# Weight planes of two thresholds stacked in 64 rows each, with one product a plane, and p·V in plain float32

## What was changed

A part is now half as large in distinct values: 64 rows of 512, loaded twice, into the upper and the lower 64 partitions. A plane compares the upper copy with one threshold and the lower copy with the next (bias, slope and bound come from a column per partition), so 15 thresholds make 8 planes, and a round has six half parts: 48 planes instead of 45. The limbs stand in one 128 x 128 matrix for each pair, high limbs in 64 output columns and low limbs in the other 64, so a plane takes one product instead of two. The sum has the high limbs in its upper 64 rows and the low limbs in its lower; four products with a folding matrix of 64 columns add the two and turn the result, in place of four transposes. The steps that come once a part (load, maxima, scale, turn, copy, store) come six times a round instead of three, the load in two transfers each. ScalarE makes 24 of the 48 planes of a round (before: 15 of 45 beside the indexer, 25 of 45 in the attention).

In the attention the turned probabilities are copied out once, unsplit, and the values are weighed in one plain float32 product of 256 columns for the first 128 keys, in place of three fp32r passes; the split of V, done once before the indexer, is gone. The turns of the parts move to other places in the order, in the units behind the transposes of the same unit. The mask is the 0/1 result of one comparison, and the identity that brings it in carries the factor -1e30.

```diff
-    STEPS = len(NF4_STEPS)
-    PARTS = 3
+    PAIRS = (len(NF4_STEPS) + 1) // 2
+    PARTS = 6
     W = D
-    PLANES = PARTS * STEPS
-    RING = 5
+    PLANES = PARTS * PAIRS
+    RING = 6
+    ROWS = (slice(0, 64), slice(64, P))
...
-        self.limbs, self.sides = sb("limbs", [P, self.STEPS, 2, P], FP16), sb("sides", [P, self.STEPS])
-        self.scaled, self.turned_w = sb("scaled", [P, self.W]), sb("turned", [P, self.W])
-        self.amax, self.factor = sb("amax", [P, nb]), sb("factor", [P, self.PARTS, nb])
-        self.safe, self.inv = sb("safe", [P, nb]), sb("inv", [P, nb])
+        self.limbs, self.fold = sb("limbs", [P, self.PAIRS, P], FP16), sb("fold", [P, QB])
+        self.bias, self.steep, self.bound = sb("bias", [P, self.PAIRS]), sb("steep", [P, self.PAIRS]), sb("bound", [P, self.PAIRS])
+        self.base = sb("base", [P, 3])
+        self.scaled, self.turned_w = sb("scaled", [P, self.W]), sb("turned", [P, 2, self.W // 2])
+        self.amax = sb("amax", [P, self.PARTS, nb])
...
     def vector_tables(self, dve):
 
         made = self.c.sem("dq_limbs")
-        for s in range(self.STEPS):
-            for i, limb in enumerate((self.high[s], self.low[s])):
-                self.c.nc.vector.tensor_scalar(self.limbs[:, s, i, :], self.c.ident[:, :], float(limb), None, ALU.mult
-                                               ).then_inc(made, 1)
+        for rows, at in enumerate(self.ROWS):
+            one = self.c.ident[at, at]
+            self.c.nc.vector.tensor_scalar(self.fold[at, :], one, 1.0 / NF_SCALE, None, ALU.mult).then_inc(made, 1)
+            for j in range(self.PAIRS):
+                s = self.step(j, rows)
+                for limb, cols in ((self.high, self.ROWS[0]), (self.low, self.ROWS[1])):
+                    value = float(limb[s]) if s is not None else 0.0
+                    self.c.nc.vector.tensor_scalar(self.limbs[at, j, cols], one, value, None, ALU.mult).then_inc(made, 1)
+
+
+BESIDE_INDEXER = tuple(range(0, Dequant.PAIRS, 2))
+BESIDE_PRODUCTS = tuple(range(Dequant.PAIRS))
+BESIDE_UNITS = (0, 4)
...
+    def fetch(self, act, i, p):
+
+        dq = self.dq
+        rows = dq.ROWS[p % 2]
+        src = dq.c.ins["nf"][rows, bass.ds(self.whole(i, p) * dq.W, dq.W)]
+        for copy in dq.ROWS:
+            act.dma_start(dq.v[copy, p, :], src).then_inc(dq.loaded[p], 16)
...
     def scalar_planes(self, act, i, planes):
         dq = self.dq
         for k in planes:
-            p, s = divmod(k, dq.STEPS)
+            p, j = divmod(k, dq.PAIRS)
             if not self.on_act(k):
                 continue
-            if self.act_upto[k] == self.act_upto[p * dq.STEPS]:
+            if self.act_upto[k] == self.act_upto[p * dq.PAIRS]:
                 act.wait_ge(dq.v_ready, self.part(i, p) + 2)
             act.wait_ge(dq.a_used, self.a_count(i, k) + 1)
             dq.c.nc.scalar.activation(dq.plane_a[:, self.a_slot(k), :], dq.v[:, p, :], ACT.Sign,
-                                      bias=dq.sides[:, s:s + 1], scale=dq.side[s][0]).then_inc(dq.a_ready, 1)
+                                      bias=dq.bias[:, j:j + 1], scale=dq.steep[:, j:j + 1]).then_inc(dq.a_ready, 1)
...
     def scalar_copy(self, act, i, p):
         dq = self.dq
         act.wait_ge(dq.turned, self.part(i, p) + 2)
-        act.wait_ge(dq.stored, self.part(i, p) * 16 + 16)
-        dq.c.nc.scalar.activation(dq.turned_w[:, :], dq.c.bank(self.banks[p]), ACT.Copy).then_inc(dq.copied, 1)
+        act.wait_ge(dq.stored[p % 2], (i + self.first) * (16 * dq.PARTS // 2) + (16 * (p // 2) + 16))
+        dq.c.nc.scalar.activation(dq.turned_w[:, p % 2, :], dq.c.bank(self.banks[p])[:, 0:dq.W // 2], ACT.Copy
+                                  ).then_inc(dq.copied, 1)
 
     def store(self, act, i, p):
         dq = self.dq
-        act.wait_ge(dq.copied, self.part(i, p) + 2)
-        act.dma_start(dq.c.wt[bass.ds(self.part(i, p), 1), :, :].rearrange("o p n -> (o p) n"), dq.turned_w[:, :]
-                      ).then_inc(dq.stored, 16)
+        act.wait_ge(dq.copied, self.part(i, p) + 3)
+        halves = dq.c.wt[bass.ds(self.whole(i, p), 1), :, :].rearrange("o p (b h r) -> (o p) b h r", h=2, r=QB)
+        act.dma_start(halves[:, :, p % 2, :], dq.turned_w[:, p % 2, :].rearrange("p (b r) -> p b r", r=QB)
+                      ).then_inc(dq.stored[p % 2], 16)
...
+        dve.wait_ge(dq.loaded[p], i * 32 + (self.first * 32 + 32))
+        nc.vector.tensor_reduce(dq.amax[:, p, :], self.blocks(dq.v[:, p, :]), AX_X, ALU.max, apply_absolute_value=True
                                 ).then_inc(dq.prepared, 1)
-        dve.wait_ge(dq.prepared, n * 4 + 1)
-        nc.vector.tensor_scalar(dq.safe[:, :], dq.amax[:, :], 1e-37, None, ALU.max).then_inc(dq.prepared, 1)
-        nc.vector.tensor_scalar(dq.factor[:, p, :], dq.amax[:, :], 1.0 / NF_SCALE, None, ALU.mult).then_inc(dq.prepared, 1)
-        dve.wait_ge(dq.prepared, n * 4 + 3)
-        dve.wait_ge(dq.v_ready, n + 1)
-        nc.vector.reciprocal(dq.inv[:, :], dq.safe[:, :]).then_inc(dq.prepared, 1)
+        dve.wait_ge(dq.prepared, n * 3 + 1)
+        nc.vector.tensor_scalar(dq.safe[:, :], dq.amax[:, p, :], 1e-37, None, ALU.max).then_inc(dq.prepared, 1)
+        dve.wait_ge(dq.prepared, n * 3 + 2)
+        at_least(dve, dq.v_ready, n)
+        nc.vector.reciprocal(dq.inv[:, p % 2, :], dq.safe[:, :]).then_inc(dq.prepared, 1)
...
-            dq.c.nc.vector.tensor_scalar(dq.plane_d[:, self.d_slot(k), :], dq.v[:, p, :], float(NF4_BOUNDS[s]), 2.0,
+            dq.c.nc.vector.tensor_scalar(dq.plane_d[:, self.d_slot(k), :], dq.v[:, p, :], dq.bound[:, j:j + 1], 2.0,
                                          ALU.is_gt, ALU.mult).then_inc(dq.d_ready, 1)
...
-                                            float(dq.units[0] * NF_SCALE + signs), self.wide(dq.factor[:, p, :]),
+                                            dq.base[:, base:base + 1], self.wide(dq.amax[:, p, :]),
                                             ALU.add, ALU.mult).then_inc(dq.w_ready, 1)
...
-            pe.matmul(out, dq.limbs[:, s, 0, :], plane, start=s == 0, stop=False)
-            pe.matmul(out, dq.limbs[:, s, 1, :], plane, start=False, stop=last_step
-                      ).then_inc(dq.summed if last_step else used, 1)
+            last_pair = j == dq.PAIRS - 1
+            pe.matmul(dq.c.bank(self.banks[p]), dq.limbs[:, j, :], plane, start=j == 0, stop=last_pair
+                      ).then_inc(dq.summed if last_pair else used, 1)
 
     def tensor_turn(self, pe, i, p):
 
         dq = self.dq
         pe.wait_ge(dq.w_ready, self.part(i, p) + 1)
+        used = dq.a_used if self.on_act((p + 1) * dq.PAIRS - 1) else dq.d_used
         for b in range(KT):
-            cols = slice(b * P, (b + 1) * P)
-            last = pe.transpose(dq.c.bank(self.banks[p])[:, cols], dq.scaled[:, cols], dq.c.ident[:, :])
+            last = pe.matmul(dq.c.bank(self.banks[p])[:, b * QB:(b + 1) * QB], dq.scaled[:, b * P:(b + 1) * P],
+                             dq.fold[:, :], start=True, stop=True)
             if b == 0:
-                last.then_inc(dq.d_used, 1)
+                last.then_inc(used, 1)
         last.then_inc(dq.turned, 1)
...
-        nc.vector.tensor_tensor(same[:, :, :], score[:, :, :], work[:, :, :], ALU.is_equal).then_inc(self.compared, 1)
-        dve.wait_ge(self.compared, 1)
         dve.wait_ge(self.masked, 2)
-        nc.vector.tensor_scalar(c.mask[:, :, P:], same[:, :, :], NEG, None, ALU.mult).then_inc(self.compared, 1)
+        nc.vector.tensor_tensor(c.mask[:, :, P:], score[:, :, :], work[:, :, :], ALU.is_equal).then_inc(self.compared, 1)
...
-        beside = Beside(c.dequant, 0, lambda k: k % c.dequant.STEPS % 3 == 0, 0, (7, 6, 7))
-
-        edges = (0, 8, 15, 23, 30, 38, 45, 45, 45)
-        planes_at = lambda slot: range(edges[slot], edges[slot + 1])
+        beside = Beside(c.dequant, 0, lambda k: k % Dequant.PAIRS in BESIDE_INDEXER, 0, (7, 6) * 3, lambda p: 0)
+
+        planes_of = lambda p: range(p * Dequant.PAIRS, (p + 1) * Dequant.PAIRS)
...
-                            beside.tensor_planes(pe, i, planes_at(2 * e - 1))
+                            beside.tensor_planes(pe, i, planes_of(2 * e - 1))
+                            beside.tensor_turn(pe, i, 2 * e - 2)
                         if not (last and e == 3):
                             head(i * 4 + (e + 5), 1 - e % 2)
+                        if e < 3:
+                            beside.tensor_planes(pe, i, planes_of(2 * e))
                         if e:
-                            beside.tensor_turn(pe, i, e - 1)
-                        beside.tensor_planes(pe, i, planes_at(2 * e))
+                            beside.tensor_turn(pe, i, 2 * e - 1)
                         score_of(i * 4 + (e + 4), e % 2)
...
-        p0h, p0l, p1 = sb("p0h", [P, 2, 2, S], F32R), sb("p0l", [P, 2, 2, S], F32R), sb("p1", [P, 2, 2, P])
+        turned_p = sb("turned_p", [P, 2, 2 * (S + P)])
+        p0 = lambda s, h: turned_p[:, s, h * S:(h + 1) * S]
```

(115 more changed lines are left out.)

164 lines of the change are left out of this document (89 added, 75 removed).

## The computation

```python
iw = hidden @ idx_weights_w * IDX_H ** (-0.5)
idx_scores = einsum('bqn,bnqk->bqk', iw, relu(einsum('bqnd,bkd->bnqk', iq, ik))) * IDX_D ** (-0.5)
_, topk_idx = top_k(where(causal, idx_scores, -inf), TOPK)
...
attn = softmax(where(mask[:, None], scores, -inf), axis=-1)
out = einsum('bhqk,bhkd->bqhd', attn, v).reshape(b, s, H * VD) @ o_w

def nf4_quant_dequant(w):                       # w1, w2: 1376 x 512; w3: 512 x 1376
    flat = w.reshape(-1, 64)
    absmax = max(abs(flat), axis=1, keepdims=True)
    normalized = flat / where(absmax == 0, 1.0, absmax)
    idx = searchsorted((NF4_CODE[:-1] + NF4_CODE[1:]) * 0.5, normalized)
    return (NF4_CODE[idx] * absmax).reshape(w.shape)
```

## Baseline

| | before |
|---|---|
| median of 3 | 2522.3 us |
| the profiled execution | 2524.36 us (span 2522.4) |
| TensorE (PE) busy | 2343.1 us, 93% |
| VectorE (DVE) busy | 1526.5 us, 61% |
| ScalarE (ACT) busy | 1205.0 us, 48% |
| GpSimd (POOL) busy | 877.7 us, 35% |
| mean granted TensorE clock | 0.976 of full |
| indexer rounds, about | 126 to 234 us of the span |
| attention groups, about | 240 to 905 us of the span |

### Profiler output for the unedited kernel

How to read it: one execution, slowest core, us unless ns; L and a number is a source line. 1 busy time by engine, 2 the same in 40 slices (tenths; PEclk the granted TensorE clock), 3 DMA queues, 4 the chain that set the end, 5 groups by cost and what they waited for, 6 DMA issues and landing times. The chain is left out here.

```text
span 2522.4 us, 38313 instructions
## 1 busy us (share of the span) xinstructions
PE 2343.1 (93%) x13466; PEld 1946.4 (77%) x13466; DVE 1526.5 (61%) x2964; ACT 1205.0 (48%) x2535; POOL 877.7 (35%) x1024
## 2 busy tenths in 40 slices
PE   6897789899999988997999999999999999998999
PEld 4665467666766667886898988889898988987887
DVE  7666866777667765334666566666666566666421
ACT  2553656666666633223554545445454545443311
POOL 2321743454435510040534435253534435221000
PEclk8899999999999999998999999999999999998999
DMA  3122121111011113011010010101010010001200
GB/s 107 39 67 77 67 63 56 51 59 47 21 59 51 34 51 100 1 35 42 9 39 14 1 43 9 43 9 43 9 39 13 1 43 10 9 20 53 75 17 17
DMA packets 63537, 97.40 MB, mean 39 GB/s; under 512 B 6906, under 2 KB 35322, under 8 KB 61818
## 3 DMA queue, kind: packets, MB, share of 16 engines
q1 hardware_dynamic: 53562, 77.19, 9.4%
q10 hardware_dynamic: 9792, 17.83, 2.2%
HBM read 83.20 MB, written 15.99 MB: 39 GB/s over the span
## 5 line engine op out<-in xcount | busy, mean ns | idle before, releaser
L2279 POOL TENSOR_SCALAR a_prob<-a_prob,a_rec 128x768 f32<-128x768 f32 x256 | 233.8, 913 | 586.1 <-DVE a_rec L2549 586.1
L2443 ACT ACTIVATE a_ph<-psum 128x768 fp32r<-128x768 f32 x256 | 207.9, 812 | 431.5 <-PE psum L2320 431.5
L2554 DVE TENSOR_TENSOR a_pl<-psum,a_ph 128x768 fp32r<-128x768 f32 x256 | 244.8, 956 | 117.3 <-ACT a_ph L2443 116.9
L2543 DVE TENSOR_REDUCE a_nmax<-psum 128x1 f32<-128x768 f32 x256 | 244.3, 954 | 55.2 <-PE psum L87 53.8
L87 PE MATMUL psum<-a_ph,a_vh 128*128 128x256 f32 x768 | 235.9, 307 | 10.3 <-DVE a_ol L2560 9.4
L2436 ACT ACTIVATE a_prob<-psum,a_nmax 128x768 f32<-128x768 f32 x256 | 229.9, 898 | 17.7 <-DVE a_nmax L2543 17.5
L87 PE MATMUL psum<-a_ph,a_vl 128*128 128x256 f32 x768 | 218.1, 284 | 0.0
L87 PE MATMUL psum<-a_pl,a_vh 128*128 128x256 f32 x768 | 218.1, 284 | 0.0
L2320 PE MATMUL psum<-ident,a_prob 128*128 128x128 f32 x1536 | 211.7, 274 | 5.1 <-DVE a_pl L2554 2.8
L2320 PEld LDWEIGHTS psum<-ident,a_prob 128*128 128x128 f32 x1536 | 179.1, 141 | 22.7 <-issue 9.9
L87 PE MATMUL psum<-a_kh,a_qh 128*128 128x384 f32 x512 | 173.7, 339 | 1.4 <-DVE a_ql L2568 1.4
(11 more groups left out here) (302 smaller groups left out, 6391.2 us busy)
## 6 DMA issues: line engine op xcount, KB each, us to landing
a_raw<-in_group SPq DMA_DIRECT2D x8, 2048.0 KB, 9.9
a_raw<-in_group SPq DMA_DIRECT2D x8, 1536.0 KB, 7.6
g_wl<-dequantised SPq DMA_DIRECT2D x22, 512.0 KB, 3.5
dq_v<-in_nf ACTq DMA_DIRECT2D x35, 256.0 KB, 2.7
dequantised<-dq_turned ACTq DMA_DIRECT2D x33, 256.0 KB, 2.1
a_raw_o<-in_wo SPq DMA_DIRECT2D x16, 512.0 KB, 3.6
ix_raw<-in_idx_wq SPq DMA_DIRECT2D x16, 256.0 KB, 2.7
g_wl<-dequantised SPq DMA_DIRECT2D x44, 48.0 KB, 2.6
```

The source lines that it names most:

```text
L2279: nc.gpsimd.tensor_scalar(prob[:, v % 2, :], prob[:, v % 2, :], rec[:, v % 2:v % 2 + 1], 1.0, ALU.mult, ALU.mult).then_inc(normed, 1)
L2443: nc.scalar.activation(key_tiles(ph[:, (v // 2) % 2, :, (v % 2) * P:(v % 2 + 1) * P]), turned_banks, ACT.Copy).then_inc(pt_hi, 1)
L2543: nc.vector.tensor_reduce(nmax[:, s:s + 1], c.psum[:, 2 * s:2 * s + 2, 0:HK], mybir.AxisListType.XY, ALU.max, negate=True).then_inc(maxed, 1)
L2554: nc.vector.tensor_tensor(key_tiles(pl[:, m, :, cols]), turned_banks, f32(key_tiles(ph[:, m, :, cols])), ALU.subtract).then_inc(pt_lo, 1)
```

## Expected

TensorE was taken to bound the kernel where the change acts. 17 us beside the indexer, 45 in the groups and 1 from the selection and V's split summed to -63 us: 2459 us, range 2443 to 2482.

## On the chip

Run time went up by 0.59%.

The changed kernel takes 2536.68 us (median of four, 2535.52 to 2540.63) against 2521.57 us before: ratio 1.0059, 95% interval 1.0044 to 1.0074. It is 15 us slower where 63 us less were forecast. The profiled execution took 2536.35 us, span 2534.4.

What follows compares the result with a forecast made beforehand.

Steps and rivals of the forecast that it cites:

- 79 us net: TensorE's order, removed less added work: net 7.7 us a round beside the indexer and about 7 in a group.
- 62 of those reach the end: Whole kernel: 17 us beside the indexer and 45 in the groups (6 for each of seven, 3 for the first).
- TensorE bounds the kernel where the change acts: Indexer, units, queries: TensorE busy 106.8 of 108.0, 34.9 of 37.7, 30.9 of 34.7 us; VectorE and ScalarE 50 to 76%.
- what leaves TensorE's order shortens the time until the next engine fills up: Indexer, units and queries: work removed from TensorE saves time until another engine is full; not all of it reaches the end.
- The 9.0 us of products removed a round: Each round: 90 plane products, one every 0.21 to 0.22 us, become 48, 9.0 us less.
- The term for it, the folding products: Each round on TensorE: twelve more folding products than transposes, at 0.11 us each, add 1.3 us.
- its unlikely way to a slower time: Eleven rounds: twelve loads, six stores hold up ScalarE, TensorE waits over 8 us a round, about 2545 us; slower 0.03.
- ScalarE's plane at 0.72 us: Beside the indexer: ScalarE makes nine more planes a round, 0.72 us each.
- Beside the indexer 17 us were counted: Three rounds beside the indexer: 17 of 23 us reach the end, as ScalarE's planes and VectorE near TensorE's shortened time.
- The queries of the first group hide behind the top-k: First head group: its queries hide behind the top-k, so it saves 3 us where each of seven others saves 6.
- The wait at the first units: In a group: the first unit waits for its exponentials and normalising whatever the fill is; no size given.
- The weighing of the values: Attention: three fp32r passes a head become one plain product of 256 columns, about 0.45 to 0.5 us; nothing to 1.3 a group.

## Afterwards

### Why the prediction was wrong

**The main cause: work taken off TensorE is worth little more than a third of its length here, and what came along with it costs more than that.** The prediction took 99 us of plane products away, counted 79 us net of what the change adds on TensorE, and let 62 of those reach the end, nearly four fifths. With every plane product issued twice in the changed kernel, 114 us of TensorE work, the time rose by only 42 us, 37%; at that share the 99 us are worth 37 (an estimate; the share was measured with the change's other costs in place). Against that stand three things the change brought along, each undone alone: the folding product in place of four transposes 23.5 us, the half parts' loads issued as two of 64 rows 14.9 us, the slope read from a column 7.8 us; all three undone together 35.8 us, since some hide behind others. Undoing the fold alone gives a kernel 0.34% faster than before, undoing the second load alone one that equals it (ratio 1.0000): either of the two makes up for the whole loss of 15 us. With all three undone the kernel is 0.83% (21 us) faster than before. By subtraction 16 to 21 us are missing (37 or 42 less the 21); as savings don't add up here, that figure is rough, and its causes stay open. Not undone, and not tried one by one, are the six scalings and preparations a round for three, the six stores in small pieces (0.60 us each to issue, 0.35 before), VectorE's longer planes, the order of the work, and the clock (0.96 of full in the attention with the three undone, 1.00 before).

**"TensorE bounds the kernel where the change acts" was the step that failed first.** The prediction went on: what leaves TensorE's order shortens the time until the next engine fills up. This was read from busy shares (30.9 of 34.7 us in the queries). In the query stage of a group TensorE got half the plane work, 3 us less, and the stage took 25.65 us before and 25.65 to 26.5 after; with the plane products doubled it took 25.9 to 26.1. So a chain of others sets this stage. With a cheaper plane on ScalarE it fell to 24.7 to 25.5 us, which shows ScalarE's planes in that chain (three after four of the queries now, two after most before); the rotation on VectorE and GpSimd and the copies between them are read from the waits and weren't tried.

**The 9.0 us of products removed a round was right in amount:** over four groups the plane products took 76.5 us of TensorE's time before (from start to next start) and 42.7 after, 8.4 a group.

**The fold was mis-sized.** The term for it, the folding products, was counted as twelve more products of 0.11 us, 1.3 us a round. Four folds take 0.94 us a half part against 0.46 us for four transposes a part: 6 x 0.94 - 3 x 0.46 = 4.3 us a round, 33 us more than counted over eleven rounds; put back to transposes alone it gave 23.5. In the units (24 planes of two products before, 26 of one after: -4.7 us; two more turns and the fold: +2.8; p·V: +1.0) little is left, and the stage went from 35.2 to 34.7 us.

**The loads were named and left out of the sum.** The prediction had them only as its unlikely way to a slower time: transfers in ScalarE's order hold up its planes and cost 8 us a round, 2545 us. The mechanism is there, but it isn't the whole of the slower time: halving the number of loads gave back 14.9 us over eleven rounds. That the 2545 us lie near the 2536.68 measured is luck: the rest of the slower time came from the fold and from the small worth of the products. Before, three loads and three stores a round took 3 x 0.34 + 3 x 0.35 = 2.1 us of ScalarE's sequencer; after, twelve loads and six stores 12 x 0.56 + 6 x 0.60 = 10.3 us. Beside the indexer ScalarE stood 15.0 of 108 us because its sequencer was issuing. With one load a half part (6 x 0.34 us) that wait was gone, the last rectification of the indexer's scores on ScalarE, which ends that stage, came 8.0 us earlier, and the kernel was 14.9 us faster. No wait of TensorE names a load: it shows as ScalarE's "issue", an idle time which a list of what TensorE waits for doesn't hold.

**The operand columns were missed.** The prediction took ScalarE's plane at 0.72 us (a mean) from a kernel in which its slope was a constant. With the slope in a column the median is 804 ns against 709; VectorE's plane went from 418 to 479 ns (bound in a column) and its scaling from 691 to 743. On ScalarE this is worth 7.8 us, by the run with a constant slope. The page "ScalarE: Activation LUTs" of the Trainium skill, in the section "What ACT_TABLE_LOAD costs", says that each pointer operand (a column with one value a partition) adds about 93 ns; the trace agrees, with 95.

**Beside the indexer 17 us were counted and none came.** The last rectification starts 1.6 us later. With doubled plane products (31 us of work) it starts 20.8 us later still, so TensorE's work did count; what the change added took the gain back. Undone alone, the second load brings the start forward by 8.0 us, the fold by 2.3, the slope's column by 1.4; all three together by 12.5, to 226.2 us, 10.9 ahead of before where 17 were counted. VectorE is then busy 98 of 108 us, which makes it the likely next limit there; that wasn't tried.

**"The queries of the first group hide behind the top-k" failed.** Before, its query loop took 38.4 us and ended at 289 us, 6 us ahead of the mask. After, it took 52.7 us and ended at 300 us, 3.5 us behind the mask, and the first scores came 6.7 us later (303.4 against 296.7). Two causes show. One is the clock: TensorE was granted 0.73 of it in the loop instead of 0.96. Waiting for ScalarE's planes doesn't explain that by itself, since TensorE waited as long a query before, with the clock at 1.00; the loop before had two products a plane between such waits:

```profile
262.44 0.39 PE L579 MATMUL psum<-dq_plane_a,dq_limbs 128*128 128x512 f16 x1 [1.74 <-ACT dq_plane_a L485]
```

With the idle time filled by products that nothing reads the clock was 0.90 and the scores came 3.4 us earlier; of the whole time that run gained 2 us, within its interval. The other is the turn of the first half part, which the change put in the middle of the loop: it waits for a scaling that stands behind the ninth round of the top-k on VectorE. With the idle time filled, 10.7 of the 11.1 us by which the loop was still longer than before lay in the two queries around that turn. So once the clock is back it is the turn's place, not ScalarE's third plane after a query, that holds the loop. Moving it wasn't tried.

**The wait at the first units grew instead of staying.** From the end of the queries to the first transposes of a unit it takes 12.5 to 13.5 us instead of 11.4, and 12.3 to 13.7 even with the three things undone. Half part one is scaled, and four planes instead of three are made, on VectorE ahead of the maxima of the first unit; the fill on TensorE is half as long. This is read from the traces; moving those instructions wasn't tried.

**The weighing of the values was sized right.** It was counted as nothing to 1.3 us a group; put into the kernel before alone, it left the time as it was (ratio 0.9999). In the changed kernel it wasn't undone.

### What to carry to other kernels

- Before halving the work of the busiest engine, see in each stage what it would wait for if it were faster. 89% busy beside three engines at 50 to 75% that feed it in turn is no proof; doubling the same instructions and seeing how much of their length the time rises by (here 42 of 114 us) is a cheap test.
- Price everything that is multiplied with a cut: here a plain float32 product for a transpose (23.5 us), two transfers for one on an engine that also computes (14.9 us), a column for a constant (7.8 us), 35.8 us together, ate nearly all that half the products gave.
- When transfers are issued from a computing engine, add their issue times to that engine's order, and look for idle time put down to "issue"; where a tile can be filled by one transfer of all rows, do that.
- Where an engine works in program order, check what an instruction moved into its loop waits for: here, with the loop's other idle time filled, the turn waited 6.5 us in the first group's queries and took back what was gained ahead of it.

### What the runs showed of the hardware

- While ScalarE's sequencer issues a run of transfers (four in 2.54 us), the engine stands once its queued activations are done. A transfer of 128 rows took 0.34 us to issue, one of 64 rows, with half the bytes, 0.56; a store of a half part, in pieces of 256 bytes, 0.60 against 0.35 for one of a whole part.
- A plain float32 product cost the same with 64 columns as with 128: the folding products step by 0.94 us / 4 = 0.235 us, those of 128 columns by 0.22. Each has two entries, with a weight load of 190 to 192 ns beside each. The page "FP8 and Floating Point Precision" of the Trainium skill, under "TensorE Precision Notes", says that true float32 takes four passes. The 128 columns agree: a float16 product of 512 columns steps by 0.215 us. For 64 columns the same reckoning, an estimate (4 x 64 / 512 x 0.215 us), gives 0.108 us; the measurement is twice that and decides.
- A ScalarE operation with a second operand column was 95 ns longer (709 to 804), a VectorE compare with one column 61 ns longer (418 to 479).
- In a loop with idle time of 1.8 us in most steps of 7 us TensorE was granted mostly its lower level of 1.2 GHz (0.73 of full on average); with that time filled it was granted 2.4 GHz ahead of the turn and behind it (1.00), and 3.4 us more of plane products over the same loop didn't bring it back (0.69 to 0.83 from 260.6 us on). In the kernel before it had 1.7 us of such idle time in each 5 us, with more products between, and was granted 1.00 for most of that loop (0.96 on average): the idle time alone doesn't tell the level.
